# Splitting the last output tile of a batched attention-and-scan kernel into 24 early and 8 late rows

**Trace summary.** The page is one execution under the profiler, slowest core; times in us unless marked ns, Lnnn a source line. Parts: engine busy times, 40 slices in busy tenths (PEclk is TensorE's granted clock), DMA queues, the critical chain, the costliest instruction groups (busy, mean ns, idle before and its releaser), DMA issues.

```text
span 203.6 us, 8192 instructions; the slowest of 8 cores (202.3 to 203.6 us)
## 1 busy us (share of the span) xinstructions
PE 193.1 (95%) x3730; PEld 120.2 (59%) x3730; DVE 68.1 (33%) x188; ACT 80.6 (40%) x318; POOL 32.7 (16%) x43
## 2 busy tenths in 40 slices
PE   7788999999997999999999999999999999999991
PEld 7667677776775766665675565556556546433221
DVE  3566963545268213123123123123123114100000
ACT  2144376656634733333333333333333333333330
POOL 2225579700001001102002002002001100200000
PEclk9999999999999999999999999999999999999999
DMA  5899800000000000000000000001001001000000
GB/s 130 207 335 187 184 0 3 2 0 3 3 3 0 3 3 3 3 10 22 3 25 10 3 9 22 6 0 34 3 0 32 3 0 29 3 3 27 3 0 26
DMA packets 5714, 6.85 MB, mean 34 GB/s; under 512 B 496, under 2 KB 5168, under 8 KB 5680
## 3 DMA queue, kind: packets, MB, share of 16 engines
q1 hardware_dynamic: 5392, 6.19, 12.2%
q10 hardware_dynamic: 288, 0.14, 0.2%
HBM read 5.28 MB, written 1.05 MB: 31 GB/s over the span
## 4 chain that ended last, share of the span: by engine, by line
PE 88%; DVE 3%; issue 2%; DMA 2%; ACT 2%; SPq 0%; DVEq 0%; ACTq 0%
PE unit L888 34%; PE unit L1093 12%; PE bank L837 6%; PE unit L767 4%; PE bank L895 4%; PE unit L919 4%; PE unit L748 4%; PE bank L734 4%; PE bank L725 3%; PE bank L713 3%; DMA x_in<-in_x 2%; PE unit L930 2%; PE bank L881 2%; PE bank L692 1%; DVE neg_max L506 1%
## 5 line engine op out<-in xcount | busy, mean ns | idle before, releaser
L888 PE MATMUL unit<-packed 128*32 128x192 f32 (+3 forms) x510 | 111.6, 313 | 0.0
L467 ACT ACTIVATE yu<-unit 64x4 f32<-64x4 f32 x255 | 43.9, 172 | 84.3 <-PE unit L1093 84.3
L1093 PEld LDWEIGHTS unit<-yu,packed 128*32 128x32 f32 x1020 | 36.8, 108 | 58.5 <-ACT yu L467 50.3
L1093 PE MATMUL unit<-yu,packed 128*32 128x4 f32 x1020 | 59.1, 183 | 0.1
L888 PEld LDWEIGHTS unit<-packed 128*32 128x32 f32 x510 | 42.6, 110 | 0.0
L837 PE MATMUL bank<-v_aug,probs_exp 128*32 128x33 f32 x896 | 31.6, 202 | 0.0
L342 POOL TENSOR_TENSOR rstd<-rstd,minus_half 128x1 f32<-128x1 f32 x8 | 4.4, 552 | 116.2 <-DVE rstd L623 116.2
L506 DVE TENSOR_REDUCE neg_max<-unit 128x4 f32<-128x1024 f32 x16 | 18.9, 1220 | 3.9 <-PE unit L748 3.5
L837 PEld LDWEIGHTS bank<-v_aug,probs_exp 128*32 128x32 f32 x896 | 19.8, 110 | 0.2 <-issue 0.2
L398 ACT ACTIVATE probs_exp<-unit 128x1024 f32<-128x1024 f32 x16 | 15.9, 1025 | 6.3 <-PE unit L771 6.3
L919 PE MATMUL unit<-packed,oT 128*32 128x128 f32 x224 | 12.3, 281 | 0.0
(11 more groups left out here) (118 smaller groups left out, 202.3 us busy)
## 6 DMA issues: line engine op xcount, KB each, us to landing
x_in<-in_x SPq DMA_DIRECT2D x4, 256.0 KB, 7.9
resid<-in_x SPq DMA_DIRECT2D x4, 256.0 KB, 11.8
out<-out_sb SPq DMA_DIRECT2D x8, 128.0 KB
c_in<-in_ctx SPq DMA_DIRECT2D x3, 256.0 KB, 8.2
packed<-in_pack SPq DMA_DIRECT2D x1, 736.0 KB, 9.1
wkv<-in_wkvT SPq DMA_DIRECT2D x2, 256.0 KB, 6.4
wq<-in_wqT SPq DMA_DIRECT2D x1, 256.0 KB, 7.7
prob_in<-in_ctxb_2048x SPq DMA_DIRECT2D x1, 256.0 KB, 7.9
```

Source lines behind the costliest of these rows:

```text
L467: act.activation(yu[0:S, t // TO, :, t % TO], z_bank, ACT.Silu).then_inc(y_ready, 1)
L888: pe.matmul(clock_bank[:, 0:columns], aT2[:, 0:HD], woT[:, 0, 0:columns], start=True, stop=True, tile_position=(0, P - HD))
L1093: z = pe.matmul(z_bank[HD * i:HD * i + HD], aT2[:, HD * i:HD * i + HD], yu[:, (t - 1) // TO, :, (t - 1) % TO], start=True, stop=True, tile ...
```

**Starting point.**

| | us |
|---|---|
| median of 3 runs (205.25 to 205.75) | 205.59 |
| profiled execution, its own time | 205.71 |
| its span, slowest core (core 5) | 203.6 |
| spans of the eight cores | 202.3 to 203.6 |
| TensorE busy in the span | 193.1 (95%) |
| ScalarE busy in the span | 80.6 (40%) |
| VectorE busy in the span | 68.1 (33%) |
| mean granted clock, by core | 0.995 to 1.000 |

**Task.**

```python
x = residual + _mha(_layernorm(builder_state, g1, beta1), _layernorm(base_state, g1, beta1), ...)
residual = x
U = (_layernorm(x, g2, beta2) @ W_in.T + b_in) @ Bmat
def step(s, u_t):
    s = silu(s @ A.T) + u_t
    return (s, s)
_, states = scan(step, zeros((batch, S)), U.transpose(1, 0, 2))
ssm_out = einsum('tbs,sh->bth', states, Cmat)
mod = program_probs.mean(axis=1) @ W_prog.T + b_prog
return residual + ssm_out + mod[:, None, :]
```

**Modification.** The last tile gets a split at row TE = 24. Steps 25 and 26 of the last 32 make rows 0 to 23 of all four sequences (`early_output`), VectorE adds `resid`, and SyncE stores them in four transfers of 24 rows. The states of rows 24 to 31 go to a tile of their own, `late_yu`. At step 28 two products with a selection from the identity put the `resid` rows of these 32 rows into PSUM (`late_base`); the last two products add to that, VectorE copies instead of adding, and one store of 32 rows ends the kernel. The buffer of the last store is `out_sb` 0 instead of 1.

```diff
+        def state(t):
+            return late_yu[:, :, t - (T - TO + TE)] if t >= T - TO + TE else yu[:, t // TO, :, t % TO]
...
-        last_parts = [(slice(0, H // 2), out_bank[(NK - 1) % 2][:, 0:H // 2]), (slice(H // 2, H), turn_bank[:, 0])]
+        late_rows = B * (TO - TE)
+        last_parts = [(slice(0, H // 2), flat0[0:late_rows, 0:H // 2]), (slice(H // 2, H), turn_bank[0:late_rows, 0])]
...
-            for k in range(NK):
-                sp.wait_ge(out_done, k + 1 + (k == NK - 1))
+            for k in range(NK - 1):
+                sp.wait_ge(out_done, k + 1)
                 sp.dma_start(out[:, TO * k:TO * k + TO], out_sb[:, k % 2]).then_inc(stored[k % 2], 16)
-            for n in range(2):
-                sp.wait_ge(stored[n], 16 * (NK // 2))
+            last = TO * (NK - 1)
+            sp.wait_ge(early_done, 1)
+            for b in range(B):
+                sp.dma_start(out[b, last:last + TE], out_sb[TO * b:TO * b + TE, 1]).then_inc(early_stored, 16)
+            sp.wait_ge(out_done, NK + 1)
+            sp.dma_start(out[:, last + TE:last + TO], out_sb[0:late_rows, 0]).then_inc(stored[0], 16)
+            sp.wait_ge(stored[0], 16 * (NK // 2 + 1))
+            sp.wait_ge(stored[1], 16 * (NK // 2 - 1))
+            sp.wait_ge(early_stored, 16 * B)
...
-                act.activation(yu[0:S, t // TO, :, t % TO], z_bank, ACT.Silu).then_inc(y_ready, 1)
+                act.activation(state(t)[0:S], z_bank, ACT.Silu).then_inc(y_ready, 1)
...
+            dve.wait_ge(consts_pool, 2)
+            dve.tensor_copy(late_select[:], ident[:].rearrange("p (b t) -> p b t", b=B)[:, :, TE:TO]).then_inc(select_done, 1)
...
+                if k == NK - 1:
+                    shifted = dve.tensor_scalar(late_yu[S:P], u_bank.rearrange("p (b t) -> p b t", b=B)[:, :, TE:TO],
+                                                bu[S:P, :], None, ALU.add)
...
-            k = NK - 1
+            dve.wait_ge(early_psum, B)
             dve.wait_ge(base_done, NK)
-            dve.wait_ge(stored[k % 2], 16 * (k // 2))
+            dve.wait_ge(stored[1], 16 * (NK // 2 - 1))
+            dve.tensor_tensor(out_sb[:, 1], out_bank[1], resid[:, NK - 1], ALU.add).then_inc(early_done, 1)
+            dve.wait_ge(stored[0], 16 * (NK // 2))
             for n, (cols, src) in enumerate(last_parts):
                 dve.wait_ge(out_psum, B * (NK - 1) + n + 1)
-                dve.tensor_tensor(out_sb[:, k % 2, cols], src, resid[:, k, cols], ALU.add).then_inc(out_done, 1)
+                dve.tensor_copy(out_sb[0:late_rows, 0, cols], src).then_inc(out_done, 1)
...
+            def early_output(n):
+                if n == 0:
+                    pe.wait_ge(out_done, NK - 2)
+                cols = slice(H // 2 * n, H // 2 * n + H // 2)
+                for b in range(B):
+                    prod = pe.matmul(out_bank[1][TO * b:TO * b + TE, cols], yu[:, NK - 1, b, 0:TE], c2[:, cols],
+                                     start=True, stop=True, tile_position=(0, TO * b))
+                    if n == 1:
+                        prod.then_inc(early_psum, 1)
+            def late_base():
+                pe.wait_ge(base_done, NK)
+                pe.wait_ge(select_done, 1)
+                for cols, dst in last_parts:
+                    pe.matmul(dst, late_select[:].rearrange("p b t -> p (b t)"), resid[:, NK - 1, cols], start=True, stop=False)
...
+                elif k == NK and at in (25, 26):
+                    early_output(at - 25)
+                    keep_clock_tiled(96)
+                elif k == NK and at == 28:
+                    late_base()
...
-            pe.wait_ge(out_done, NK - 2)
             pe.wait_ge(y_ready, T)
             for cols, dst in last_parts:
-                pe.matmul(dst, yu[:, NK - 1].rearrange("p b t -> p (b t)"), c2[:, cols], start=True, stop=True)\
-                    .then_inc(out_psum, 1)
+                pe.matmul(dst, late_yu[:].rearrange("p b t -> p (b t)"), c2[:, cols], start=False, stop=True).then_inc(out_psum, 1)
```

More of the change, by code:

```diff
@@ L38, in xattn_seq_kernel @@
     NS = 3
+    TE = 24
     assert TO == 32 and 2 * S == P and pack.shape[1] == 2 * NG * H + NG * S + H + S
@@ L113, in xattn_seq_kernel @@
         yu = sb("yu", [P, NK, B, TO])
+        late_yu = sb("late_yu", [P, B, TO - TE])
+        late_select = sb("late_select", [P, B, TO - TE])
+        def state(t):
+            return late_yu[:, :, t - (T - TO + TE)] if t >= T - TO + TE else yu[:, t // TO, :, t % TO]
         unit = [stack.enter_context(nc.psum_tensor(f"unit{i}", [P, 4, T], F32)) for i in range(NS)]
@@ L208, in xattn_seq_kernel @@
         stored = sems("stored", 2)
+        select_done = sem("select_done")
+        early_psum = sem("early_psum")
+        early_done = sem("early_done")
+        early_stored = sem("early_stored")
         z_ready = sem("z_ready")
@@ L636, in make_input @@
                 dve.wait_ge(u_psum, 2 * (k + 1))
-                dve.tensor_scalar(yu[S:P, k].rearrange("p b t -> p (b t)"), u_bank, bu[S:P, :], None, ALU.add)\
-                    .then_inc(u_done, 1)
+                shifted = dve.tensor_scalar(yu[S:P, k].rearrange("p b t -> p (b t)"), u_bank, bu[S:P, :], None, ALU.add)
+                if k == NK - 1:
+                    shifted = dve.tensor_scalar(late_yu[S:P], u_bank.rearrange("p (b t) -> p b t", b=B)[:, :, TE:TO],
+                                                bu[S:P, :], None, ALU.add)
+                shifted.then_inc(u_done, 1)
             def output(k):
@@ L1093, in _ @@
                     z = pe.matmul(z_bank[HD * i:HD * i + HD], aT2[:, HD * i:HD * i + HD],
-                                  yu[:, (t - 1) // TO, :, (t - 1) % TO], start=True, stop=True, tile_position=(0, HD * i))
+                                  state(t - 1), start=True, stop=True, tile_position=(0, HD * i))
                 z.then_inc(z_ready, 1)
```

**Outcome.** Run time went down by 0.92%.

The changed kernel takes 203.77 us (median of 5 runs, 203.70 to 204.11) where the kernel before takes 205.60 (205.25 to 205.75). The ratio is 0.9908, with a 95% interval of 0.9892 to 0.9923: 1.83 us less, and by the interval 1.6 to 2.2. Five more runs later gave 204.02 beside 205.48, ratio 0.9924 (0.9912 to 0.9936), 1.46 us less.

A forecast was written before the change was run, and what follows sets the result against it. The prediction took a serial chain, the scan at 0.50 us a step and then a tail, as the bound. Store 1.0 + products 0.1 - step 28 0.1 - waits 0.1 = 0.9 us less: 204.7 us, between 204.1 and 205.3.

The forecast's parts named there:

- The last store: In the tail: 32 rows of 1 KB instead of 128 take 0.75 instead of 1.75 us, 1.0 us less.
- If the slow start stays: In the last store's transfer: six slices still carry some 18 KB, so 32 rows need 0.6 us and 0.15 us more.
- The shorter products: In the tail: the products load 32 columns of weights instead of 128, giving 0.1 us at most.
- VectorE's two operations: In the tail: the copies have as many columns as the additions had, so about 0.28 us each stays.
- The two products with the selection at step 28: In the scan: step 28 swaps a filler for two products that aren't tiled, costing 0.1 us.
- Two more waits behind the last store: At the kernel's end: two more waits follow the last store, costing under 0.1 us.
- SyncE in time: Before the last store: four early issues of 0.54 to 0.6 us end at about 199.1, before 199.8.
- The feared delay: Early stores' issues take about 1 us each, last store 0.9 us late, about 206.0 us; chance of slower 0.06.

**Why the prediction was right in direction and too small.**

The prediction was 204.7 us, 0.9 us less, within 204.1 to 205.3. The first measurement was 203.77, outside the range; five more runs gave 204.02, also outside. The direction and the main cause, a shorter last store, were right. Two terms were too small, two costs too large, and one gain wasn't seen. That unseen gain, at the front of the kernel, is the largest miss and the one that put the time outside the range: the shorter tail less the cost of step 28, 1.37 us together, would alone have given 204.2 us.

- **The last store, expected 1.0 us less: too small, 1.2 us.** This is the main cause of the measured gain. From its issue to the end of the span it took 3.73 us before and 2.52 after (means of eight cores). With the store alone cut to 32 rows the kernel took 204.35 us instead of 205.46. The step that failed here took the slow start of the 128-row transfer (about 18 KB in six slices of 0.1 us) as a fixed cost ("If the slow start stays"). It doesn't stay: 32 KB move in about 0.5 us without it. Nor is the number of rows what counts: 128 rows cut to 256 B each, also 32 KB, gave 204.25 us and 2.5 us from issue to end.
- **The shorter products, expected 0.1 us at most: too small, 0.19 us.** From the end of the last Silu to the store's issue it took 1.26 us before and 1.07 after. Half of it is the start. The 128-column product started 0.15 us after the Silu (198.57 to 198.72), just as the clock-keeping product that began at 198.36 and took 0.37 ended. The 32-column product started 0.06 us after it (198.24 to 198.30), while such a product ran until 198.40. The rest lies between the start of the first product and the store's issue, 1.11 us before and 1.01 after. VectorE's two operations kept their time (0.49 us in all before, 0.48 after), as predicted.
- **The two products with the selection at step 28, expected to cost 0.1 us: 0.02 us.** One interval between Silus was 0.52 instead of 0.50 us.
- **Two more waits behind the last store, expected under 0.1 us:** no cost shows. The changed kernel has 2.52 us from issue to end, and the kernel before with only a 32-row store 2.56.
- **SyncE in time: right.** The four early stores were issued from 196.34 to 197.90, at 0.39 us each where 0.54 to 0.6 was expected, and the last store went out at 199.31. The feared delay didn't occur.
- **A gain at the front, not predicted: 0.39 us.** This step failed too. The change also adds a wait and a 128x32 copy at the front of VectorE's program, and the prediction put them at nothing without a reason. Before, VectorE stood still for some 0.4 us ahead of its third maximum of the attention scores at about 22.7 us, waiting for nothing that the profile shows, and TensorE's logits hung on it. With the copy in front this gap is gone on all eight cores (0.48 to 0.08 us). It came back on all eight when the copy was moved behind the attention part, and went when the copy alone was added to the kernel before. From the first scores to the first logits TensorE took 6.58 to 6.60 us on every core without the copy in front and 6.19 to 6.21 with it, and what follows up to the scan took the same. In time the two runs are weaker evidence (204.13 and 205.25 us, both with intervals wide enough for no effect); in the mean span of all cores over all runs they are 0.26 us more than the changed kernel and 0.35 us less than the kernel before, each difference uncertain by some 0.06 us. Whether the 0.39 us reach the end of the kernel whole is thus not shown.

The sum by the traces is 1.2 + 0.19 - 0.02 + 0.39 = 1.76 us, between the two measurements of the whole change, 1.83 and 1.46 us. That the front contributes is shown by the two values of the gap and of TensorE's interval around it. Why VectorE stands still there is inferred: its own operations, their order and the semaphores around the third maximum are the same in both kernels, and only what precedes them in its instruction stream differs, which points to the supply of instructions. The Trainium skill, "Runtime: NRT & Kernel Launch", section "Instruction fetch mechanics", says that an engine's instructions stream in by blocks of 16 KiB and that crossing a block's boundary is "mostly hidden". If this gap is such a crossing, it wasn't hidden. The traces hold transfers of instructions close to it: between 20.8 and 26.7 us every core has one of 8 KB on one queue and one of 16 KB on another, the first since its start. For core 1 of the changed kernel, 20.8 to 21.4 us:

```profile
q14 instruction: 1, 0.01, 8.5%
```

The one of 8 KB starts 0.64 to 2.29 us after the start of the third maximum on all 32 cores of the four kernels without the copy in front (the one before, that one with either cut of its last store, and the changed one with the copy moved), never earlier. With the copy it starts from 1.72 us before it to 2.67 after, and on 8 of 32 cores earlier than 0.64. This fits a transfer that VectorE's instructions ask for at the gap in one case and sooner in the other. Which engine's instructions it brings, the traces don't say, so the cause of the gap stays open. Inserting other instructions of the same number was not tried.

**What to carry to other kernels.**

Nothing in this kernel hid its last store, so at the end of a kernel give most of a last tile to a store that runs beside the remaining work, and size the last one by its bytes; don't extrapolate a slow start seen in a large transfer as a fixed cost. When a change adds instructions at the front of an engine's program, compare that engine's idle gaps that have no releaser in both traces, even far from the change: a gap that appears on every core with the same length to within 0.03 us is not scatter. Before crediting such a gain to the idea of the change, put the added instructions alone into the old kernel.

**What the runs showed of the hardware.**

- A store of 128 rows of 1 KB to HBM ran at 20 to 50 GB/s for 0.6 us and then at 90 to 110 (the kernel before, its slowest core). The queue's row of the kernel before for 199.5 to 203.6 us (packets, MB, share of 16 engines):

```profile
q1 hardware_dynamic: 132, 0.13, 10.8%
```

  10.8% of 16 engines over 4.1 us is 7.1 us of engine time in 1.75 us of transfer, so about 4 of 16 engines worked. The four early stores reach higher shares in the changed kernel (196 to 201.9 us, slices of 0.15 us), 4 to 5 tenths in their busiest slices:

```profile
DMA  0000000140240230510000000000000122000000
GB/s 0 0 0 0 0 0 0 28 125 14 56 104 7 76 91 0 132 35 0 0 0 0 0 0 0 0 0 0 0 0 0 49 56 90 28 0 0 0 0 0
```

- The Trainium skill, "DMA: Bandwidth & Descriptors", section "Why a DMA increments its semaphore by 16 and not by 1", says that a transfer uses the largest number of engines up to 16 that divides the slowest dimension of both sides. The last store has 4 sequences as its slowest dimension in HBM, so 4 engines by that rule, and the trace agrees with its 4. An early store has 24 rows on both sides, so 12 engines. The packets of 4 B in the traces agree in number with both: a last store brings 4 of them beside its rows (36 packets for 32 rows, 132 for 128), and the four early stores bring 48, 12 each. The row of the changed kernel for 196 to 201.9 us has them together, 52:

```profile
DMA packets 180, 0.13 MB, mean 22 GB/s; under 512 B 52, under 2 KB 180, under 8 KB 180
```

  No run here stored the last rows with another slowest dimension.
- A product with 32 columns of weights started 0.06 us after the Silu that it waited for, beside a filler product on other columns; one with 128 columns started 0.15 us after it, when the filler ended. That it waited for the filler is read from two traces, not tested.
